# Filter stage's features, places and edge weights in other words of the memory, and loaded beside the last two node tiles of layer 2

## The chip, the cores and the metric

One core of one Trainium2 chip runs the kernel; seven cores are idle. The metric is the device time of one execution in microseconds. Time before: 4578.47 us, the median of 3 runs (4574.04 to 4581.03).

## What is computed

A graph of 6250 nodes (features of 128) and 106250 edges sorted by target goes through three edge-convolution layers and then one continuous-filter convolution. Cut to what matters:

```python
def conv(h, l):                       # three layers, H = 256 hidden
    m = mlp(concat([h[dst], h[src] - h[dst]]), phi_w1[l], ..., phi_w2[l], ...)
    agg = segment_sum(m, dst) / deg
    return mlp(agg, psi_w1[l], psi_b1[l], psi_w2[l], psi_b2[l])

h = relu(conv(x, 0)) + (x @ proj_w + proj_b)
h = relu(conv(h, 1)) + h
x = layernorm(x + conv(h, 2))

# the filter stage; f_ij: 20 features of each edge, rcut_ij: a weight of each edge
h   = x @ W_in2f
Wij = (ssp(f_ij @ W_f1 + b_f1) @ W_f2 + b_f2) * rcut_ij      # ssp(t) = softplus(t) - log 2
agg = segment_sum(h[idx_j] * Wij, idx_i)                     # idx_i = src, idx_j = dst
x   = layernorm(x + ssp(agg @ W_o1 + b_o1) @ W_o2 + b_o2)
```

## The kernel before, in words

The edges are cut into 208 groups of 512 (4 tiles of 128). A round is 4 groups, so there are 52 rounds for each of the three layers and for the filter stage. Every engine runs a program of its own, written out by hand in order; semaphores join them.

**Layers.** GpSimd gathers the source rows of each group from the node table B in DRAM, SP loads the window of 42 nodes of table A that the group's targets lie in (three bf16 parts of each), TensorE spreads the window over the edges with a one-hot matrix, VectorE adds, ScalarE applies relu, TensorE sums the messages into windows and VectorE adds these to `agg`. Five rounds behind the edges each layer also does its nodes, one tile of 128 per round, 49 tiles (0 to 48). The last two tiles, 47 (in `work`) and 48 (in `last_work`, which lies in the buffers of G and in PX), are done behind the last edges in `node_rest` of each engine. In layer 2 a node tile goes: sums (L1134), means on VectorE (`N.mean`), first psi product (`N.u`, L1142), second (L1152), residual and norm with a square root on ScalarE (L848), transpose (L1183), copy (L854), product with W_in2f (L1189), its split into three bf16 parts, the last on VectorE (L1669, which raises `s_hlo`), and the store to the filter table in DRAM by SP (L484, which raises `s_hst` when it lands). ScalarE zeroes the tile's sums (`zero_sums`, L798).

**Filter stage.** For each group SP loads the edge features `fbuf` (20 x 512, in_fT, L601), the window of the filter table (L502, of 128 columns where layers 0 to 2 have 256) and the target places `rel`. TensorE makes the hidden product of the *next* group (`hidden`, L1315), spreads the window (L1335) and makes the filter of this group (L1339, L1343). ScalarE copies the spread rows (L1004) and does the softplus of the next group in four operations (L980, L982, L986, L987). VectorE closes the softplus (L2057), multiplies filter, edge weight `rcut_t` and rows (L2079) and adds a column (L2082). GpSimd then scatters the four tiles of the group to `sorted_messages` in DRAM (L733), where they lie by buckets of 128 source nodes; the places to which they go (`place_i`) were worked out in layer 1 and stored in DRAM. From round 14 (`LAG`) on SP also loads the sorted rows (L616) and TensorE (L1354) and VectorE (L2094, L2108, L2110) sum them with the base of each half group (`node_base`). Behind the last scatter the rest of the sums is done, then the output product and the norm.

**What sets the order at the border of layer 2 and the filter stage.** The SP queue: the stores of tiles 45 to 48 of the filter table, then a wait for all means and zeroings, the loads of `rcut_t` (848 words on 128 partitions), `loc_place_b` (1664 words) and `node_base`, a wait until all 49 stores have landed (`s_hst`), the flag of `any_outside` read into a register (L413; a path for inputs that this data doesn't take), and then per group one feature load, one window, one `rel`; each window reads its base into a register first (L500). TensorE's queue: a wait for the last part of the last tile (`s_hlo`), then `hidden(0)`, `hidden(1)`, the spread of group 0. ScalarE's: the table with exp and ln is loaded behind the last tile (L975); layer 2 uses a table with the square root. VectorE waits for weights, places and bases before its first filter work. The three loaded tensors and the stage's scratch (`a_b`, `e_b`, `l_b`, `sp_b`, `xj_b`) lie in planes 1 and 2 of `agg` [128 x 3 x 6656 words]; `hT`, where the layers keep h, is read last in layer 1, and its first 3096 words hold sorted rows in the filter stage.

Of the kernel before, what the change touches and what calls it, by code (L numbers as in the profile page):

```python
# [21 lines left out]
F32 = mybir.dt.float32  # L22
# [5 lines left out]
P = 128  # L28
# [45 lines left out]
def build(nc, xT, xN, src, dst, rcut, fT, phi_w1, phi_b1, phi_w2, phi_b2, psi_w1, psi_b1, psi_w2,  # L74
          psi_b2, psi_b2_last, proj_w, proj_b, w_in2f, w_f1, b_f1, w_f2, b_f2, w_o1, b_o1, w_o2, b_o2, out):
    ctx = ExitStack()
    with ctx:
# [149 lines left out]
        zone = agg[:, 1:3, :].rearrange("p a n -> p (a n)")  # L227
        part = lambda n, dt=F32: part_of(zone, n, dt)
        fbuf = part(UNROLL * GROUP)[0:RBF, :].rearrange("p (s e) -> p s e", s=UNROLL)
        a_b, e_b, l_b = part(GROUP), part(GROUP), part(GROUP)  # L230
        sp_b = part(2 * GROUP).rearrange("p (s e) -> p s e", s=2)
        xj_b = part(2 * GROUP).rearrange("p (s e) -> p s e", s=2)
        xj_far = part(GROUP)
# [4 lines left out]
        node_base = part(HALVES, I32)  # L238
# [179 lines left out]
        def _(sp):  # L418
# [76 lines left out]

            def load_window(l, g, u):
# [11 lines left out]
            with nc.allow_non_contiguous_dma(reason="rows of a table"):  # L508
# [32 lines left out]
                for l in range(LAYERS):  # L541
# [6 lines left out]
                    with sp.If(any_outside(sp)):  # L548
# [9 lines left out]
                        else:  # L558
                            load_x_rows(0)
                            with sp.Fori(1, NB, 1) as t:  # L560
                                load_x_rows(t)
                                store_filter_rows(t - 1)
                            store_filter_rows(NB - 1)
                    with sp.Else():
# [8 lines left out]
                        else:  # L573
# [9 lines left out]
                            for t in range(LOOPED - 2, NB - 1):  # L583
                                store_filter_rows(t)
# [5 lines left out]

                sp.wait_ge(N.mean, LAYERS * NB)
                sp.wait_ge(N.zero, LAYERS * NB)
                sp.dma_start(rcut_t, rcut).then_inc(s_rcut, 16)
                sp.wait_ge(s_spill, 32)
                sp.dma_start(loc_place_b, route_d).then_inc(s_back, 16)
                sp.dma_start(node_base[0:1, :], base_d).then_inc(s_back, 16)
                def load_f(i, u):
                    g = i * UNROLL + u
                    if isinstance(g, int) and g >= UNROLL:
                        sp.wait_ge(s_Z, g - UNROLL + 1)  # L600
                    sp.dma_start(fbuf[:, u, :], fT[:, bass.ds(g * GROUP, GROUP)]).then_inc(s_f[u], 16)  # L601
# [31 lines left out]
                for u in range(UNROLL):  # L633
                    load_f(0, u)
                    load_window(LAYERS, u, u)
                    load_rel(u + 2, (u + 2) % UNROLL)
                with sp.Fori(1, LAG, 1) as i:
                    filter_loads(i)
# [142 lines left out]
        def _(act):  # L781
# [13 lines left out]
            def zero_sums(l, t):  # L795
                act.wait_ge(N.z, l * NB + t + 1)
                planes = 2 if l < LAYERS - 1 else 1
                act.activation(agg[:, 0:planes, node_tile(t)], zeros[:, 0:1].unsqueeze(1).to_broadcast([P, planes, P]),  # L798
# [1416 lines left out]
```

## Time and profile before

| | us |
|---|---|
| median of 3 runs | 4578.47 |
| the profiled execution | 4575.36 |
| its span in the trace | 4573.6 |
| TensorE busy (matmul) | 3385.4 |
| GpSimd busy | 3239.8 |
| VectorE busy | 2845.2 |
| ScalarE busy | 1637.2 |

All times in the trace count from the start of the span. The three layers take it up to about 3290, the filter stage follows. An engine's row in a timeline gives start, duration, line and operation, and in brackets how long the engine had been idle and for what. The SP queue's rows are the issues of its DMAs, and the duration there is that of the issue, not of the transfer.

### The profile page before, as it was taken

The page shows a single profiled execution, that of the slowest core. Times are in us where ns is not written, and L with a number is a line of the kernel's source. Part 1 is how long each engine was busy: PE and PEld are TensorE (multiplying, and loading weights), DVE is VectorE, ACT ScalarE, POOL GpSimd, SP SyncE. Part 2 cuts the span into 40 slices and gives each one's busy share as a digit, 9 for nine tenths or more (in the row PEclk, how much of TensorE's full clock was granted, in tenths as well). Part 3 has the DMA queues.
Part 4 walks back from the last instruction along what each step waited for, and adds up shares of the span by engine and source line. Part 5 has one row for each costly group of instructions (what it writes and reads, how often), then busy time and mean ns, then how long its engine had stood idle before and what let it go on. Part 6 is the DMA issues. An engine that isn't in the chain of part 4 may idle for free. (4 is left out here: it accounts for less than half of the span.)

```text
span 4573.6 us, 99807 instructions
## 1 busy us (share of the span) xinstructions
PE 3385.4 (74%) x23396; PEld 2823.0 (62%) x23396; DVE 2845.2 (62%) x7939; ACT 1637.2 (36%) x2837; POOL 3239.8 (71%) x3402
## 2 busy tenths in 40 slices
PE   6667777777677777677667676677689888888876
PEld 5666666666566666666556666566555566666664
DVE  5677665656466666666445555555544577777776
ACT  3232232322223323233223223332365565655613
POOL 6777777777677777777677777777577777777720
PEclk8898898899798998998888888888865799999999
DMA  8777777776677777777555555555433566666763
GB/s 257 168 187 185 182 186 185 186 186 176 150 180 182 186 187 181 185 184 184 143 145 152 152 150 152 151 151 151 123 90 92 139 170 166 173 167 167 171 160 98
DMA packets 730807, 752.43 MB, mean 165 GB/s; under 512 B 124399, under 2 KB 632328, under 8 KB 730590
## 3 DMA queue, kind: packets, MB, share of 16 engines
q0 software_dynamic: 146432, 382.32, 30.9%
q1 hardware_dynamic: 474398, 315.72, 29.7%
q10 hardware_dynamic: 109888, 53.39, 4.1%
q8 instruction: 33, 0.54, 0.1%
q14 instruction: 56, 0.46, 0.0%
HBM read 584.33 MB, written 166.72 MB: 164 GB/s over the span
## 5 line engine op out<-in xcount | busy, mean ns | idle before, releaser
L730 POOL DMA_INDIRECT G<-B_table,idx x2496 | 2382.2, 954 | 813.3 <-issue 724.0
L1083 PE MATMUL PO<-hot,M 128*128 128x126 f32 x9984 | 1463.4, 308 | 101.6 <-ACT M L910 98.7
L1083 PEld LDWEIGHTS PO<-hot,M 128*128 128x128 f32 x9984 | 1385.6, 222 | 191.5 <-ACT M L910 131.0
L1786 DVE TENSOR_TENSOR M<-PX,G 128x1024 f32<-128x1024 f32 x624 | 763.5, 1224 | 930.9 <-DMA G<-B_table,idx 852.3
L910 ACT ACTIVATE M<-M 128x1024 f32<-128x1024 f32 x624 | 659.6, 1057 | 1904.7 <-DVE M L1786 1898.4
L733 POOL DMA_INDIRECT sorted_messages<-G,idx x832 | 806.8, 970 | 284.2 <-issue 215.3
L1103 PE MATMUL PX<-A,hotT 126*128 126x256 bf16 x2496 | 421.9, 296 | 369.5 <-DVE M L1786 339.6
L1103 PEld LDWEIGHTS PX<-A,hotT 126*128 126x128 bf16 x2496 | 238.3, 104 | 457.9 <-issue 306.2
L1354 PE MATMUL PT<-M,hT 128*128 128x128 f32 x2496 | 365.1, 293 | 113.0 <-DVE agg L2110 80.6
L1354 PEld LDWEIGHTS PT<-M,hT 128*128 128x128 f32 x2496 | 316.1, 199 | 159.4 <-issue 66.1
L1749 DVE TENSOR_SCALAR hotT<-rel,node_of 126x512 bf16<-126x512 bf16 x834 | 315.5, 378 | 23.7 <-PE PO L1335 14.1
L1768 DVE TENSOR_TENSOR agg<-agg,PO 128x84 f32 (+1 forms) x624 | 158.6, 254 | 257.6 <-issue 167.8
L1315 PE MATMUL PX<-agg,wf 20*128 20x512 f32 x418 | 284.5, 766 | 25.9 <-DMA agg<-in_fT 25.9
L1343 PEld LDWEIGHTS PX<-wf,agg 128*128 128x128 f32 x1664 | 275.3, 235 | 9.5
L1343 PE MATMUL PX<-wf,agg 128*128 128x128 f32 x1664 | 273.2, 319 | 0.0
L1004 ACT ACTIVATE agg<-PO 128x512 f32<-128x512 f32 x208 | 124.2, 597 | 408.1 <-PE PO L1335 405.9
L2079 DVE SCALAR_TENSOR_TENSOR G<-agg,PX 128x128 f32<-128x128 f32 x832 | 231.6, 341 | 3.3 <-PE PX L1343 3.3
L1142 PE MATMUL PX<-node_w,v 128*128 128x128 f32 x576 | 108.2, 316 | 145.5 <-DVE node_w L1604 145.3
L2094 DVE TENSOR_TENSOR M<-PO,hT 128x512 f32<-128x512 f32 x312 | 206.9, 684 | 8.4 <-DMA hT<-sorted_messages 4.5
L1756 DVE TENSOR_TENSOR hot<-iota,dst_f 128x168 f32<-128x168 f32 x626 | 203.5, 325 | 0.0
L2057 DVE SCALAR_TENSOR_TENSOR agg<-PX,agg 128x512 f32<-128x512 f32 x209 | 143.4, 686 | 75.2 <-ACT agg L987 45.0
L1142 PEld LDWEIGHTS PX<-node_w,v 128*128 128x128 f32 x576 | 84.6, 211 | 159.0 <-DVE node_w L1604 159.0
(255 smaller groups left out, 3670.8 us busy)
## 6 DMA issues: line engine op xcount, KB each, us to landing
rel<-relative_targets SPq DMA_DIRECT2D x834, 126.0 KB
hT<-sorted_messages SPq DMA_DIRECT2D x312, 258.0 KB
sorted_messages<-inv ACTq DMA_DIRECT2D x404, 129.0 KB
G<-B_table,idx POOLq DMA_INDIRECT x2496
A<-A_table SPq DMA_DIRECT2D x624, 63.0 KB
A_table<-node_w SPq DMA_DIRECT2D x96, 192.0 KB
sorted_messages<-G,idx POOLq DMA_INDIRECT x832
B_table<-node_w SPq DMA_DIRECT2D x96, 128.0 KB
```

The lines of the kernel that those rows point to most:

```text
L730: pool.indirect_dma_start(out=G[:, u, j * H:(j + 1) * H], out_offset=None, in_=B_d[l][:, :], in_offset=at).then_inc(s_G[u], 16)
L733: pool.indirect_dma_start(out=sorted_d[:, :], out_offset=at, in_=rows[:, u, j, :], in_offset=None).then_inc(s_G[u], 16)
L910: act.activation(M[:, u % 2, :], M[:, u % 2, :], ACT.Relu).then_inc(s_M, 1)
L1083: mm = pe.matmul(PO[:, s, h * WIN3:(h + 1) * WIN3].rearrange("p (r w) -> p r w", r=3), M[:, s, j * H + h * P:j * H + (h + 1) * P], hot[:, ...
L1103: mm = pe.matmul(PX[:, j // 2, (j % 2) * H:(j % 2 + 1) * H], hotT[:, u % 2, j * P:(j + 1) * P], A3[:, u, :], start=True, stop=True)
L1315: pe.matmul(PX[:, s, :], wf1[:, :], fbuf[:, u4, :], start=True, stop=True).then_inc(s_Z, 1)
L1343: mm = pe.matmul(PX[:, 2 + u % 2, j * D:(j + 1) * D], sp_b[:, u % 2, j * P:(j + 1) * P], wf2[:, :], start=False, stop=True, skip_group_che ...
L1354: mm = pe.matmul(PT[:, u % 2, j // 2 * P:(j // 2 + 1) * P], sorted_rows[:, u, j, 0:D], hot128[:, u % 3, j, :], start=(j % 2 == 0), stop=(j ...
L1749: dve.tensor_scalar(hotT[:, u % 2, :], rel[:, u % UNROLL, :], node_of[0:WIN3, :], None, ALU.is_equal).then_inc(s_hotT, 1)
L1786: dve.tensor_tensor(out=M[:, u % 2, :], in0=PX[:, 0:2, :].rearrange("p b f -> p (b f)"), in1=G[:, u, :], op=ALU.add).then_inc(s_add, 1)
L2079: dve.scalar_tensor_tensor(out=rows[:, u, j, 0:D], in0=xj_b[:, u % 2, j * D:(j + 1) * D], scalar=rcut_t[:, t], in1=PX[:, 2 + u % 2, j * D: ...
L2094: dve.tensor_tensor(out=hot128[:, u % 3, :, :], in0=PO[:, 1, 0:P].unsqueeze(1).to_broadcast([P, TILES, P]), in1=sorted_rows[:, u, :, D:ROW ...
```

## The change

Places: `fbuf`, `a_b` and `xj_far` go to `hT` behind the sorted rows; the weights, places, `iota_t` and the rest of the scratch stay in `agg`, in plane 2 alone; `node_base` takes the last words of plane 2. Order: SP issues the first four feature loads, the weights and the places in a new function `first_filter_loads`, between the stores of tiles 46 and 47. The bases are loaded behind the first four windows, with a wait of VectorE's for them at round `LAG`. TensorE waits for `s_hlo` behind its first two hidden products. ScalarE's table load stands behind the square root of tile 48. Layer 2 zeroes two planes of the sums.

```diff
@@ -224,18 +224,20 @@
         ends_last = [ends, ends2][(NB - 1).bit_length() % 2 - 1]
 
         taken[0] = 0
-        zone = agg[:, 1:3, :].rearrange("p a n -> p (a n)")
-        part = lambda n, dt=F32: part_of(zone, n, dt)
-        fbuf = part(UNROLL * GROUP)[0:RBF, :].rearrange("p (s e) -> p s e", s=UNROLL)
-        a_b, e_b, l_b = part(GROUP), part(GROUP), part(GROUP)
+        part = lambda n, dt=F32: part_of(agg[:, 2, :], n, dt)
+        at_f = SLOTS * TILES * ROW
+        fbuf = hT[0:RBF, at_f:at_f + UNROLL * GROUP].rearrange("p (s e) -> p s e", s=UNROLL)
+        a_b, xj_far = (hT[:, at_f + k * GROUP:at_f + (k + 1) * GROUP] for k in (UNROLL, UNROLL + 1))
+        e_b, l_b = part(GROUP), part(GROUP)
         sp_b = part(2 * GROUP).rearrange("p (s e) -> p s e", s=2)
         xj_b = part(2 * GROUP).rearrange("p (s e) -> p s e", s=2)
-        xj_far = part(GROUP)
         rcut_t = part(TABLE)
         loc_place_b = part(2 * EDGE_TILES)
         loc_f, place_i = loc_place_b[:, 0:EDGE_TILES], loc_place_b[:, EDGE_TILES:].bitcast(I32)
         iota_t = part(P)
-        node_base = part(HALVES, I32)
+        assert at_f + (UNROLL + 1) * GROUP <= (NB - 2) * P and taken[0] <= (NB - 2) * P
+        node_base = agg[:, 2, NPAD - HALVES:].bitcast(I32)
+        assert taken[0] <= NPAD - HALVES
 
         rows = G[:, :, 0:TILES * ROW].rearrange("p u (t w) -> p u t w", w=ROW)
         sorted_rows = hT[:, 0:SLOTS * TILES * ROW].rearrange("p (u t w) -> p u t w", u=SLOTS, w=ROW)
@@ -493,6 +495,22 @@
                     if stores and u == 2:
                         store_A_rows(l, i - BEHIND - 2)
 
+            def load_f(i, u):
+                g = i * UNROLL + u
+                if isinstance(g, int) and g >= UNROLL:
+                    sp.wait_ge(s_Z, g - UNROLL + 1)
+                sp.dma_start(fbuf[:, u, :], fT[:, bass.ds(g * GROUP, GROUP)]).then_inc(s_f[u], 16)
+
+            def first_filter_loads():
+
+                sp.wait_ge(N.u, (LAYERS - 1) * NB + NB - 2)
+                for u in range(UNROLL):
+                    load_f(0, u)
+                sp.wait_ge(N.mean, (LAYERS - 1) * NB + NB - 2)
+                sp.dma_start(rcut_t, rcut).then_inc(s_rcut, 16)
+                sp.wait_ge(s_spill, 32)
+                sp.dma_start(loc_place_b, route_d).then_inc(s_back, 16)
+
             def load_window(l, g, u):
                 c = l * GROUPS + g
                 if not (isinstance(c, int) and c < 2):
...
@@ -580,25 +599,15 @@
                                 store_filter_rows(i - BEHIND - 2)
                             load_x_rows(NB - 2)
                             load_x_rows(NB - 1, last_work)
-                            for t in range(LOOPED - 2, NB - 1):
-                                store_filter_rows(t)
+                            store_filter_rows(LOOPED - 2)
+                            store_filter_rows(LOOPED - 1)
+                            first_filter_loads()
+                            store_filter_rows(NB - 2)
                             store_filter_rows(NB - 1, last_work)
                     if l == 1:
                         sp.wait_ge(s_place, 3)
                         sp.dma_start(route_d, loc_place).then_inc(s_spill, 16)
                         sp.dma_start(base_d, node_base_r[0:1, :]).then_inc(s_spill, 16)
-
-                sp.wait_ge(N.mean, LAYERS * NB)
-                sp.wait_ge(N.zero, LAYERS * NB)
-                sp.dma_start(rcut_t, rcut).then_inc(s_rcut, 16)
-                sp.wait_ge(s_spill, 32)
-                sp.dma_start(loc_place_b, route_d).then_inc(s_back, 16)
-                sp.dma_start(node_base[0:1, :], base_d).then_inc(s_back, 16)
-                def load_f(i, u):
-                    g = i * UNROLL + u
-                    if isinstance(g, int) and g >= UNROLL:
-                        sp.wait_ge(s_Z, g - UNROLL + 1)
-                    sp.dma_start(fbuf[:, u, :], fT[:, bass.ds(g * GROUP, GROUP)]).then_inc(s_f[u], 16)
 
                 sp.wait_ge(s_hst, 16 * NB)
                 with sp.If(any_outside(sp)):
@@ -631,9 +640,10 @@
                                 load_rows(i - LAG, k)
 
                 for u in range(UNROLL):
-                    load_f(0, u)
                     load_window(LAYERS, u, u)
                     load_rel(u + 2, (u + 2) % UNROLL)
+                sp.wait_ge(N.mean, LAYERS * NB)
+                sp.dma_start(node_base[0:1, :], base_d).then_inc(s_spill, 16)
                 with sp.Fori(1, LAG, 1) as i:
                     filter_loads(i)
                 sp.wait_ge(s_clear, 16 * CLEARS)
@@ -794,8 +804,7 @@
 
             def zero_sums(l, t):
                 act.wait_ge(N.z, l * NB + t + 1)
-                planes = 2 if l < LAYERS - 1 else 1
-                act.activation(agg[:, 0:planes, node_tile(t)], zeros[:, 0:1].unsqueeze(1).to_broadcast([P, planes, P]),
+                act.activation(agg[:, 0:2, node_tile(t)], zeros[:, 0:1].unsqueeze(1).to_broadcast([P, 2, P]),
                                ACT.Copy).then_inc(N.zero, 1)
 
             def hidden_relu(l, t, w=work):
@@ -889,7 +898,10 @@
                     second_filter_rows(a - 1)
                     zero_sums(l, b)
                     hidden_relu(l, b, last_work)
-                    for step in (deviation, turned_rows, first_filter_rows, second_filter_rows):
+                    deviation(a)
+                    deviation(b, last_work)
+                    act.preload_act_table_set("natural_log_exp_and_others")
+                    for step in (turned_rows, first_filter_rows, second_filter_rows):
                         step(a)
                         step(b, last_work)
 
@@ -968,11 +980,11 @@
                     node_whole(l, 0)
                     with act.Fori(1, NB, 1) as t:
                         node_whole(l, t)
+                    if l == LAYERS - 1:
+                        act.preload_act_table_set("natural_log_exp_and_others")
                 with act.Else():
                     rest_of_layer(l, nodes=True)
                     node_rest(l)
-
-            act.preload_act_table_set("natural_log_exp_and_others")
 
             def softplus_parts(c, s):
 
@@ -1315,8 +1327,6 @@
                 pe.matmul(PX[:, s, :], wf1[:, :], fbuf[:, u4, :], start=True, stop=True).then_inc(s_Z, 1)
 
 
-            pe.wait_ge(s_hlo, NB)
-
             def filter_step(i, u):
                 g = i * UNROLL + u
                 c = LAYERS * GROUPS + g
@@ -1324,6 +1334,8 @@
                     hidden(g + 1, 0, 0, i + 1)
                 else:
                     hidden(g + 1, (u + 1) % 2, u + 1, i)
+                if isinstance(g, int) and g < 1:
+                    pe.wait_ge(s_hlo, NB)
 
                 pe.wait_ge(s_hotT, c + 1)
                 pe.wait_ge(s_win[u], (LAYERS * (GROUPS // UNROLL) + i + 1) * 16)
@@ -2082,7 +2094,7 @@
                 dve.tensor_copy(rows[:, u, :, D], loc_f[:, bass.ds(g * TILES, TILES)]).then_inc(s_prod, 1)
 
             dve.wait_ge(s_rcut, 16)
-            dve.wait_ge(s_back, 32)
+            dve.wait_ge(s_back, 16)
             dve.wait_ge(s_zero, 1 + 2 * CHUNKS)
             dve.wait_ge(N.zero, LAYERS * NB)
             far_filter_rows()
@@ -2125,6 +2137,7 @@
             filter_round(0)
             with dve.Fori(1, LAG, 1) as i:
                 filter_round(i)
+            dve.wait_ge(s_spill, 48)
             filter_round(LAG, 0, first=True)
             with dve.Fori(LAG + 1, ROUNDS, 1) as i:
                 filter_round(i, i - LAG)
```

## Rows read from the trace of the kernel before

**Rows 1.** Page, part 1: busy time of each engine, share of the span, instructions.

```profile
PE 3385.4 (74%) x23396; PEld 2823.0 (62%) x23396; DVE 2845.2 (62%) x7939; ACT 1637.2 (36%) x2837; POOL 3239.8 (71%) x3402
```

**Rows 2.** GpSimd's scatter L733, all: durations ns, first and last start; idle before it.

```profile
L733 POOL DMA_INDIRECT sorted_messages<-G,idx x832: 963/969/1094, 3320.7 to 4382.9; - x167
  issue: 215.3, 705
```

**Rows 3.** Timeline of GpSimd: start us, us, what, idle before it and its releaser.

```profile
3320.70 1.01 POOL L733 DMA_INDIRECT sorted_messages<-G,idx  x1 [27.86 <-DVE G L2082]
3326.51 0.97 POOL L733 DMA_INDIRECT sorted_messages<-G,idx  x1 [0.97 <-DVE G L2082]
...
4370.16 0.97 POOL L733 DMA_INDIRECT sorted_messages<-G,idx  x1 [0.31 <-issue]
```

**Rows 4.** Timeline of TensorE, ScalarE and VectorE ahead of the first scatter.

```profile
3310.31 3.75 PE L1315 MATMUL PX<-agg,wf 20*128 20x512 f32 x4 [8.89 <-DMA agg<-in_fT]
...
3313.99 0.61 PE L1335 MATMUL PO<-A,hotT 126*128 126x128 bf16 x4
...
3314.88 0.59 ACT L1004 ACTIVATE agg<-PO 128x512 f32<-128x512 f32 x1
3315.12 0.69 DVE L2057 SCALAR_TENSOR_TENSOR agg<-PX,agg 128x512 f32<-128x512 f32 x1 [3.83 <-ACT agg L987]
...
3318.11 2.07 PE L1315 MATMUL PX<-agg,wf 20*128 20x512 f32 x2
...
3319.68 0.16 DVE L2082 COPY G<-agg 128x4 f32<-128x4 f32 x1
```

**Rows 5.** Timeline of the SP queue; the event behind its landing wait (L412).

```profile
3291.82 0.35 SPq L484 DMA_DIRECT2D filter_table<-node_w  x1
...
3302.73 0.36 SPq L484 DMA_DIRECT2D filter_table<-G  x1
...
3304.10 0.29 SPq L596 DMA_DIRECT2D agg<-bucket_bases  x1
3305.43 0.35 SPq L601 DMA_DIRECT2D agg<-in_fT  x1
3306.78 0.38 SPq L502 DMA_DIRECT2D A<-filter_table  x1
...
L412 SPq EVENT_SEMAPHORE  x1: 17/17/17, 3304.4 to 3304.4; - x1
```

**Rows 6.** Timeline where layer 1 passes to layer 2: SP queue, then TensorE.

```profile
2235.30 0.40 SPq L502 DMA_DIRECT2D A<-A_table  x1
...
2238.13 1.01 PE L1103 MATMUL PX<-A,hotT 126*128 126x256 bf16 x4 [8.98 <-DMA A<-A_table]
```

**Rows 7.** Stretches: PE, PEld, DVE, ACT, POOL busy us, then clock, DMA share, GB/s.

```profile
3290.00:3300.00 10.00, 3.86 (x16) 3.08 (x15) 5.58 (x25) 2.73 (x11) 0.24 (x1) 0.79 0.03 11
3305.00:3310.00 5.00, 0.00 (x0) 0.00 (x0) 0.00 (x0) 0.00 (x0) 0.00 (x0) 0.50 0.78 276
3370.00:3380.00 10.00, 9.21 (x31) 5.38 (x30) 4.30 (x15) 5.93 (x10) 7.73 (x8) 0.50 0.37 95
4120.00:4140.00 20.00, 14.10 (x75) 10.20 (x74) 10.24 (x33) 8.40 (x14) 14.47 (x16) 0.83 0.63 172
4240.00:4260.00 20.00, 18.11 (x115) 12.74 (x113) 16.38 (x51) 13.09 (x22) 15.35 (x16) 1.00 0.73 174
```

**Rows 8.** Timeline of TensorE and ScalarE at the end of the node work.

```profile
3300.63 0.80 PE L1189 MATMUL PT<-win2f,G 128*128 128x128 f32 x2
...
3299.05 0.28 ACT L854 ACTIVATE node_w<-PX 128x128 f32<-128x128 f32 x1 [1.30 <-PE PX L1183]
3300.30 0.28 ACT L854 ACTIVATE G<-PX 128x128 f32<-128x128 f32 x1 [0.77 <-PE PX L1183]
3302.39 1.28 ACT L975 ACT_TABLE_LOAD   x1
```

**Rows 9.** ScalarE's zeroing L798: durations ns min/median/max, and its forms.

```profile
L798 ACT ACTIVATE agg<-zeros x147: 292/405/416, 203.8 to 3291.4; 128x256 f32 x90, 128x128 f32 x45, 128x256 f32<-128x256 f32 x8, 128x128 f32<-128x128 f32 x4
```

More of the change, by code:

```diff
@@ L582, in _ @@
                             load_x_rows(NB - 1, last_work)
-                            for t in range(LOOPED - 2, NB - 1):
-                                store_filter_rows(t)
+                            store_filter_rows(LOOPED - 2)
+                            store_filter_rows(LOOPED - 1)
+                            first_filter_loads()
+                            store_filter_rows(NB - 2)
                             store_filter_rows(NB - 1, last_work)
```

## The prediction

> **What bounds the kernel now.** I read the page first: PE, POOL and DVE are each busy 62 to 74% of the span [rows 1], so shares alone decide nothing. The filter stage is the last quarter of the run, and I asked for GpSimd's scatter in it, L733: 832 of them of 0.969 us, the first at 3320.7, the last at 4382.9 [rows 2]. That is 1062.2 us for 831 steps. With the 0.30 us of issue that stands ahead of each [rows 2] a step is 0.969 + 0.30 = 1.27; at 1.274, the spacing of undisturbed ones (ten steps from 4370.16 to 4382.90 are 12.74 [rows 2, 3]), 831 steps are 1059. So in 1062 us GpSimd lost only some 3 us to waits. The reader is to see that the filter stage is a train of scatters at GpSimd's own pace, 5.10 us per group of four, and that what stands behind its last one (4573.6 − 4383.9 = 190 us of sums, output product and norm) hangs on that last one. A stage of this kind starts when its first scatter starts, so **the place to look is the gap ahead of 3320.70**, where GpSimd waits 27.86 us for VectorE's L2082 [rows 3].
>
> Back from that scatter: VectorE's product for group 0 ends with L2082 at 3319.68; in its queue that stands behind the softplus of group 1 (L2057), and this behind ScalarE, which copied the rows of group 0 (L1004) at 3314.88 and then did its four operations for group 1; ScalarE and TensorE both started late, TensorE at 3310.31 after 8.89 us of waiting for the load of the edge features in_fT [rows 4]. The SP queue shows why the features are late: the table's last store goes out at 3302.73, the edge weights (128 partitions of 848 words, 424 KB), the places (1664 words, 832 KB) and the node bases follow, the last of these at 3304.10, the first features only at 3305.43, the first window of the filter table at 3306.78 [rows 5]. While these 1.26 MB move, the DMA engines are 78% busy at 276 GB/s [rows 7].
>
> **The change part by part.**
>
> *The loads moved ahead of the last two stores.* SP issues the store of tile 46 at 3291.82, and its next one (tile 47) only when VectorE is done with that tile near 3302.3 [rows 5]. What the new loads wait for is behind them by then: the means and first psi products of tiles up to 46, without which that store could not be, and the places stored in layer 1. Six issues of some 0.4 us, 2.4 us in all, end near 3294.5. GpSimd, ScalarE and TensorE queue nothing behind SP here; the only things queued behind these six are the stores of tiles 47 and 48, at 3302.3 and 3302.73. The DMA engines are 3% busy from 3290 to 3300 [rows 7]. 1256 KB plus 160 KB of features at 276 GB/s are 5.1 us, so everything has landed near 3299.5, some 3 us ahead of the store of tile 47. Cost nothing; if that cover were gone, both stores and all below would slip by what the loads overrun.
>
> *TensorE and ScalarE start early.* The first two L1315 no longer stand behind the wait for the table. The last filter product L1189 ends near 3301.4 [rows 8]; the granted clock was 0.50 of full, 1.2 GHz, in the idle stretch behind it [rows 7], so I take the slow duration: 3.75 us for both groups [rows 4], done near 3305.2. From the first L1315 to VectorE's L2057 for group 0 it was 3315.12 − 3310.31 = 4.8 us [rows 4], so that comes near 3306.2. All of that lies inside the wait for the table's window, below, so its 3.75 us leaves the path entirely.
>
> *What is late next: the window.* TensorE's L1335 for group 0 needs the window of the filter table, and that needs the last store to have landed. The table is finished where it was. The store is issued at 3302.73; the instruction after its landing wait (L412) runs at 3304.4 [rows 5], so it landed by 3304.4, in at most 1.67 us. Before, SP was issuing until 3304.39 anyway, so the wait may have been shorter. From there SP reads the flag of the If, 1.04 us (3304.39 to 3305.43), and the window's base, 1.00 us (end of the load at 3305.78 to 3306.78) [rows 5]. In the changed kernel both remain and the 0.35 us of the feature load between them goes: window out at 3304.39 + 1.04 + 1.00 = 3306.43. The trace of before doesn't show how long this window takes to reach TensorE, since TensorE was busy. The nearest row is the same line one layer earlier: out at 2235.30, TensorE's first L1103 at 2238.13, 2.83 us [rows 6]. That window had twice the bytes (256 columns, not 128) in as many rows, so 2.83 is the upper end; the lower is the 1.67 of the store. I take 2.83, since it is the same line and kind of transfer. L1335 then starts at 3309.26.
>
> *From there to the first scatter.* L1335 takes 0.61 at the slow clock [rows 4], so L1004 starts near 3309.9. From L1004's start to the first scatter the trace has 3320.70 − 3314.88 = 5.82 us [rows 3, 4]; it is ScalarE's copy and softplus of group 1, VectorE's L2057 and four L2079, and GpSimd's start. TensorE's part for group 0, which now follows L1335 directly, ends near 3312 and isn't in the way. First scatter at 3309.87 + 5.82 = 3315.7: **5.0 us earlier**.
>
> *The second group.* GpSimd stood 0.97 us ahead of the second group of four, 0.67 more than its issue [rows 3], because TensorE's third L1315 (3318.11, 2.07 us at the slow clock) and L1335 came late [rows 4]. In the new order TensorE has nothing left of groups 0 and 1 but their products; working the same durations forward, VectorE finishes group 1 near 3319.6, and GpSimd can take it at 3320.5, while its first four last until 3315.7 + 5.1 = 3320.8. The stall goes: **0.6 us**. Sum: 5.0 + 0.6 = 5.6 us.
>
> *Small edits.* The zeroing of sums in layer 2 takes two planes instead of one: 0.292 us becomes 0.405 [rows 9], 49 times 0.11 us on ScalarE, which is idle for two thirds of the run [rows 1] and in layer 2 waits for VectorE ahead of each relu of messages; the last of them, near 3291.4, stands in front of a wait for tile 48's psi product. Nothing. The load of the node bases follows the first windows and is wanted 260 us later. Moving features and scratch to other words changes neither shapes nor queues.
>
> *The table load moved up.* The load of ScalarE's table (1.28 us, now at 3302.39, off the path [rows 8]) goes behind the square root of tile 48. ScalarE idled 1.30 us between that square root and its next instruction, L854 at 3299.05 [rows 8]. 1.28 fits with nothing to spare: cost 0. The bound on the other side: no row shows an instruction right behind a table load. If ScalarE stays shut for as long again as the load, 1.3 us, L854 of tile 47 slips from 3299.05 to 3300.4 and that of tile 48, two short copies later, from 3300.30 [rows 8] to 3300.9, and the table with it, by 0.6 to 0.7. The Trainium skill, page "ScalarE: Activation LUTs", section "What ACT_TABLE_LOAD costs", states just this: 1283 ns of load and some 1380 ns of drain at every switch. The load's row agrees with the first figure; no row here can show the second. By that rule the saving would be 4.9 us and not 5.6.
>
> **The rivals.**
>
> A. *As above, 5.6 us saved*: for it the 3 us of slack in the whole train, which leave little room for the shift to be eaten.
>
> B. *ScalarE is shut longer than the load's own row*: the mechanism and 0.7 us of the paragraph above; saving 4.9. For it: nothing in the trace contradicts it.
>
> C. *More than 5.6.* The window lands in 1.7 us and the store's landing was not what held SP (0.35 more): 1.1 + 0.35 + 5.6 = 7.1; if the remaining 2.4 us of the train's waits also went, 9.5. Against: those waits lie scattered up to 4380 and depend on nothing moved.
>
> D. *Nothing gained.* The loads do not land early (the wait order or the queue holds them), or something I have not seen gates the first products; the train then starts at 3320.7 and the time stays. Against: 10 us of idle queue and idle DMA engines.
>
> E. *Slower.* GpSimd is the bound by a thin margin. From 3370 to 3380 TensorE at clock 0.50 is busy 9.21 of 10 us; from 4240 to 4260 at 1.00 it is busy 18.11 of 20 with the sums in it. With this load half the clock makes TensorE the bound. The row 4120 to 4140, clock 0.83, a third of it at the lower level, has GpSimd busy 14.47 where 15.2 is its pace: about 0.95 us lost per 6.7 us at the lower level [rows 7]. If the earlier start of TensorE shifted the stretches of low clock into the second part, 9.2 + 5.6 = 14.8 us would have to be lost, that is over 100 us more at half clock. Then some 4590. Against: after 3600 such stretches are short, and nothing in the second part changes but its start.
>
> **How the numbers follow.** The profiled execution took 4575.36 us, of which 4573.6 is span and 1.8 lies around it. 4575.36 − 5.6 = 4569.8. The median of the three runs, 4578.47, is 3.1 above the profiled one, and that is what will be compared: 4578.47 − 5.6 = 4572.9. A measurement of this kernel can tell about 0.2%, 9.2 us, from no change. A and B lie within it (0.12% and 0.11%), D too; C only at its far end. Chances: A 0.45, B 0.22, C 0.17 (a third of it beyond 9.2 us), D 0.11, E 0.05. The three runs of before spread by 7 us, so a measured median of A or C can by itself fall beyond 0.2% at times; I add 0.06 for that. Faster 0.12, same 0.83, slower 0.05. The range takes C's 9.5 at the lower end, 4569.0 with 2 us of spread below it, and D with 1.5 us of spread at the upper: 4567.0 to 4580.0.
>
> **What would show each step.** Right: in_fT issues from about 3292.2, all six before 3295; L1315 at about 3301.4; the first window near 3306.4, L1335 near 3309.3, the first scatter near 3315.7, no wait of 0.97 ahead of the fifth; 1062 us, or 0.6 less, to the last scatter; 190 us behind it. Rival B shows as L854 of tile 47 some 1.3 us behind the end of the table load. C shows as L1335 less than 2.3 us behind its window. E shows as a train of over 1070 us beside more windows at clock 0.50. Wrong I'd be most of all if L1335 or the softplus of group 0 waited for something that I take as done.

## The result, and the profile after

| | before | changed |
|---|---|---|
| median, us | 4576.73 (19 runs) | 4570.72 (19 runs) |
| profiled execution | 4575.36 | 4566.36 |
| its span | 4573.6 | 4564.6 |

The ratio is 0.9985, 95% interval 0.9978 to 0.9991: faster by 0.15%, 6.0 us between the medians. Forecast were 5.6 us and 4572.9. The two profiled executions differ by more, 9.0 us. The gap ahead of the scatters shows which part of that is the change. The timeline of the changed kernel's SP queue there:

```profile
3289.52 0.35 SPq L486 DMA_DIRECT2D filter_table<-node_w  x1
3289.91 1.48 SPq L502 DMA_DIRECT2D hT<-in_fT  x4
3291.44 0.35 SPq L510 DMA_DIRECT2D agg<-in_rcut  x1
3291.83 0.43 SPq L512 DMA_DIRECT2D agg<-places_and_nodes  x1
3299.97 0.34 SPq L486 DMA_DIRECT2D filter_table<-node_w  x1
3300.42 0.38 SPq L486 DMA_DIRECT2D filter_table<-G  x1
3303.79 0.40 SPq L520 DMA_DIRECT2D A<-filter_table  x1
```

The last store goes out at 3300.42, not 3302.73 [rows 5]: 2.3 us of the 9.0 were won in the three layers, which the change does not touch except for one ScalarE operation. That is spread between executions; a later profile of this same kernel had the store at 3308.70. From here on times are therefore taken from an event inside the border. All six loads are out 7.7 us ahead of the next store. The timelines of TensorE, ScalarE, VectorE and GpSimd of the changed kernel:

```profile
3299.04 3.78 PE L1327 MATMUL PX<-hT,wf 20*128 20x512 f32 x4
...
3300.10 0.29 DVE L1681 TENSOR_TENSOR G<-PT,G 128x128 bf16<-128x128 f32 x1 [0.15 <-ACT G L875]
...
3303.87 0.69 DVE L2069 SCALAR_TENSOR_TENSOR agg<-PX,agg 128x512 f32<-128x512 f32 x1 [2.36 <-ACT agg L999]
...
3305.74 0.58 PE L1347 MATMUL PO<-A,hotT 126*128 126x128 bf16 x4 [2.92 <-DMA A<-filter_table]
...
3306.36 0.60 ACT L1016 ACTIVATE agg<-PO 128x512 f32<-128x512 f32 x1 [2.63 <-PE PO L1347]
...
3311.17 0.16 DVE L2094 COPY G<-agg 128x4 f32<-128x4 f32 x1
...
3312.20 1.01 POOL L743 DMA_INDIRECT sorted_messages<-G,idx  x1 [21.65 <-DVE G L2094]
...
3317.48 0.96 POOL L743 DMA_INDIRECT sorted_messages<-G,idx  x1 [0.30 <-issue]
...
3324.46 0.97 POOL L743 DMA_INDIRECT sorted_messages<-G,idx  x1 [0.92 <-issue]
```

Where TensorE waited 8.89 us for the features [rows 4], L1327 now runs behind the last filter product, and the engine waits for the window instead, 2.92 us. From there the pattern of [rows 4] is unchanged: from ScalarE's copy to the first scatter 3312.20 − 3306.36 = 5.84 us, before 5.82. All scatters of the changed kernel:

```profile
L743 POOL DMA_INDIRECT sorted_messages<-G,idx x832: 964/969/1106, 3312.2 to 4373.8; - x167
```

SP's check of `any_outside` in the changed kernel: the event of its own wait (L414), the register load behind it (L415), and what SP waited for there:

```profile
L414 SPq EVENT_SEMAPHORE  x1: 17/17/17, 3300.8 to 3300.8; - x1
L415 SPq TENSOR_LOAD <-outside_i x1: 443/443/443, 3302.1 to 3302.1; - x1
...
SPq L415 <- DMA filter_table<-G: 1.2, 1, 1.2
```

The register load starts when the last store has landed: 3302.1 − 3300.42 = 1.7 us behind the start of its issue. The two reads, of the flag and of the window's base, take from there to 3303.79, 1.7 us more.

First to last scatter is 4373.8 − 3312.2 = 1061.6 us (before 1062.2), and 190.8 us lie behind the last (before 190.7). So the ledger of the 9.0 us is: 2.3 ahead of the last store, 3302.73 to 3320.70 against 3300.42 to 3312.20 = 18.0 − 11.8 = 6.2 at the border, 0.6 in the train, −0.1 behind it. The change is worth 6.2 + 0.6 − 0.1 = 6.7 us in this pair, of which the 0.6 may be chance (the trains listed below differ by more), and 6.0 by the medians.

### The profile page after: what moved, and what is told of

Same layout as the page of the kernel before. It is cut to its first block, busy times and chain, and to the rows that moved or that the text cites. A ratio compares the mean times of both kernels' runs of the same rounds, so it can differ in the third digit from the quotient of the medians.

```text
span 4564.6 us, 99806 instructions
## 1 busy us (share of the span) xinstructions
PE 3407.2 (75%) x23396; PEld 2846.4 (62%) x23396; DVE 2847.4 (62%) x7939; ACT 1644.5 (36%) x2837; POOL 3240.1 (71%) x3402
## 4 chain that ended last, share of the span: by engine, by line
POOL 35%; issue 28%; DMA 13%; DVE 9%; PE 8%; DVEq 3%; ACT 2%; POOLq 1%; SPq 0%; ACTq 0%
POOL G L740 30%; DMA G<-B_table,idx 9%; POOL sorted_messages L743 5%; DMA sorted_messages<-G,idx 3%; PE PX L1327 2%; PE PX L1355 1%; DVE M L2106 1%; PE PT L1366 1%; DVE agg L2120 1%; DVEq L2113 1%; DVE G L2091 1%; PE PO L1095 1%; DVE M L1798 1%; DVE hot L1768 1%; DVEq L1774 1%
## 5 line engine op out<-in xcount | busy, mean ns | idle before, releaser
L1095 PEld LDWEIGHTS PO<-hot,M 128*128 128x128 f32 x9984 | 1400.2, 224 | 177.9 <-ACT M L922 118.2
L1327 PE MATMUL PX<-hT,wf 20*128 20x512 f32 x418 | 288.3, 775 | 16.4 <-DMA hT<-in_fT 16.4
L1173 PE MATMUL PX<-w,node_w 128*128 128x256 f32 x192 | 76.8, 487 | 152.8 <-DVE node_w L1636 95.3
```

The source lines that it names most:

```text
L1095: mm = pe.matmul(PO[:, s, h * WIN3:(h + 1) * WIN3].rearrange("p (r w) -> p r w", r=3), M[:, s, j * H + h * P:j * H + (h + 1) * P], hot[:, ...
L1327: pe.matmul(PX[:, s, :], wf1[:, :], fbuf[:, u4, :], start=True, stop=True).then_inc(s_Z, 1)
```

## The experiments

Two measures are used: the **gap**, from the start of VectorE's last part of tile 48 (the last L1669 of before, L1681 of the changed kernel) to the first scatter, and the same to the **20th** scatter, which takes in the waits of the train's first groups. The gap expected was often missed by a wait that came a group later, and the second measure shows it. The event in the kernel before:

```profile
3302.41 0.29 DVE L1669 TENSOR_TENSOR G<-PT,G 128x128 bf16<-128x128 f32 x1 [0.15 <-ACT G L866]
```

Gap, 20th scatter and train (first to last scatter) are in us and come from one profiled execution each, whose spread the lines "changed, again" and "e9" show. The last column is the ratio of the times of all runs of a kernel, 10 to 19 of them, to those of before.

| kernel | gap | to 20th | train | time over before, interval |
|---|---|---|---|---|
| before | 18.3 | 43.5 | 1062.2 | |
| changed | 12.1 | 37.1 | 1061.6 | 0.9985 (0.9978 to 0.9991) |
| changed, again | 12.0 | 37.0 | 1061.2 | 0.9982 (0.9973 to 0.9991) |
| e1 loads late | 17.3 | 43.5 | 1064.0 | 1.0001 (0.9992 to 1.0010) |
| e2 loads alone | 12.0 | 36.2 | 1061.7 | 0.9986 (0.9977 to 0.9995) |
| e3 features early | 13.6 | 39.6 | 1062.0 | 0.9993 (0.9983 to 1.0002) |
| e4 features late | 16.4 | 40.8 | 1061.6 | 0.9989 (0.9980 to 0.9999) |
| e5 reads ahead of landing | 10.8 | 35.8 | 1062.9 | 0.9984 (0.9975 to 0.9993) |
| e6 windows early | 9.4 | 35.6 | 1066.4 | 0.9984 (0.9975 to 0.9993) |
| e7 loads between | 18.1 | 43.1 | 1062.2 | 1.0000 (0.9990 to 1.0009) |
| e8 reads ahead of store | 10.6 | 34.9 | 1060.4 | 0.9984 (0.9975 to 0.9993) |
| e9 = e6 again | 9.4 | 35.6 | 1065.5 | 0.9982 (0.9973 to 0.9991) |

**The unaltered kernel once more.**

> The changed kernel once more, unaltered, for comparison on the same chip. Gap (start of VectorE's last part of tile 48 to first scatter) 12.1 within 0.3; first to last scatter 1061.7 within 1; time 0.15% under before.

All three figures came out: gap 12.0, train 1061.2, ratio 0.9982.

**The two halves of the new order, apart.** The new places in memory stay in every kernel from here on. First the new order of TensorE and ScalarE with the old queue of SP:

```diff
                             store_filter_rows(LOOPED - 1)
-                            first_filter_loads()
                             store_filter_rows(NB - 2)
...
+                sp.wait_ge(N.mean, LAYERS * NB)
+                sp.dma_start(rcut_t, rcut).then_inc(s_rcut, 16)
+                sp.wait_ge(s_spill, 32)
+                sp.dma_start(loc_place_b, route_d).then_inc(s_back, 16)
+                sp.dma_start(node_base[0:1, :], base_d).then_inc(s_spill, 16)
                 sp.wait_ge(s_hst, 16 * NB)
...
                 for u in range(UNROLL):
+                    load_f(0, u)
                     load_window(LAYERS, u, u)
```

> The measure is the gap: from the start of VectorE's last part of tile 48 (the last of the two L1669 of before, L1681 of the changed kernel) to the first scatter. Before 3320.70 - 3302.41 = 18.3 us, changed 3312.20 - 3300.10 = 12.1 us. This kernel is the changed one with SP's queue as it was (weights, places and bases behind the last store, features behind the landing wait); TensorE's and ScalarE's new order stays. My theory, the early loads are the cause: gap 18.3 within 0.4, time that of before within 0.05%. Rival, TensorE's place ahead of the wait for the table is worth something by itself: gap 1.4 to 3.8 us shorter than before.

The time is that of before. The gap, 17.3, missed the expected 18.3: the features reached TensorE 3.9 us behind their issue and not 4.9. That microsecond did not last; waits of 0.96 and 1.60 us in the next groups bring the 20th scatter to 43.5, the figure of before. TensorE's place ahead of the wait for the table is worth nothing while its data is late, and the new places alone bring nothing either. Then the other half:

```diff
                     deviation(b, last_work)
-                    act.preload_act_table_set("natural_log_exp_and_others")
...
+            act.preload_act_table_set("natural_log_exp_and_others")
...
-                if isinstance(g, int) and g < 1:
-                    pe.wait_ge(s_hlo, NB)
...
+            pe.wait_ge(s_hlo, NB)
             hidden(0, 0, 0, 0)
```

> The other half: early loads and new places as in the changed kernel, but TensorE waits for the table ahead of its first hidden product and ScalarE loads its table behind the last tile, as before. My theory, the window is what comes last: the two hidden products start about 1.4 us later (near the last part's end instead of behind the last filter product), end 3.8 us on and still lie ahead of the spread L1347; gap 12.1 within 0.3, time that of the changed kernel, 0.13 to 0.15% under before. Rival, TensorE's and ScalarE's order is needed: gap 13.5, about 1.4 us of the gain lost.

The timeline of TensorE in this kernel (here L1326 and L1344 are hidden product and spread):

```profile
3305.56 3.75 PE L1326 MATMUL PX<-hT,wf 20*128 20x512 f32 x4 [1.38 <-issue]
3310.66 0.59 PE L1344 MATMUL PO<-A,hotT 126*128 126x128 bf16 x4 [1.36 <-DMA A<-filter_table]
```

Measured from the last part of tile 48 the hidden products start 1.5 us later than in the changed kernel. They end at 3309.3, and TensorE still stands idle for 1.36 us ahead of the window. Gap 12.0, ratio 0.9986: the loads alone are the whole gain. TensorE's and ScalarE's new order costs nothing and brings nothing at this point.

**The loads, apart.** Which of them: the 160 KB of features that TensorE waits for, or the 1256 KB ahead of the window in the queue? e3 leaves weights and places behind the last store:

```diff
                 for u in range(UNROLL):
                     load_f(0, u)
-                sp.wait_ge(N.mean, (LAYERS - 1) * NB + NB - 2)
-                sp.dma_start(rcut_t, rcut).then_inc(s_rcut, 16)
-                sp.wait_ge(s_spill, 32)
-                sp.dma_start(loc_place_b, route_d).then_inc(s_back, 16)
...
+                sp.wait_ge(N.mean, LAYERS * NB)
+                sp.dma_start(rcut_t, rcut).then_inc(s_rcut, 16)
+                sp.wait_ge(s_spill, 32)
+                sp.dma_start(loc_place_b, route_d).then_inc(s_back, 16)
                 sp.wait_ge(s_hst, 16 * NB)
```

> Only the four feature loads are early; weights and places (1256 KB) go out behind the last store as before. Theory that the 1256 KB hold up what is queued behind them: the window, which reached TensorE 1.95 us behind its issue in the changed kernel, takes 4.5 to 5 us (the features of before took 3310.31 - 3305.43 = 4.9), gap about 15. Rival, a small load slips past the large ones: window 2 to 2.5 us, gap 12.1 to 12.6.

From the timelines of SP, TensorE and VectorE in this kernel:

```profile
3309.32 0.40 SPq L516 DMA_DIRECT2D A<-filter_table  x1
...
3312.78 0.58 PE L1347 MATMUL PO<-A,hotT 126*128 126x128 bf16 x4 [4.44 <-DMA A<-filter_table]
...
3313.08 0.29 DVE L2134 COPY PO<-agg 128x128 f32<-128x128 f32 x1 [7.17 <-issue]
```

The window was spread at 3312.78, 3.46 us behind its issue: 1.5 us more than in the changed kernel, between the theory's 4.5 to 5 and the rival's 2 to 2.5. The large loads had gone out 2.9 us ahead of it, so part of them was through. VectorE, which waits for the places ahead of its first copy (L2134), came to it at 3313.08, just as late; that holds up the second group, while the first still follows the window. Gap 13.6, short of the expected 15, but waits of 0.75 and 1.40 us in the next groups make the 20th scatter 2.5 us later than in the changed kernel. Large loads do hold up a small one behind them; by how much depends on what is left of them. e4 leaves the features behind:

```diff
-                for u in range(UNROLL):
-                    load_f(0, u)
                 sp.wait_ge(N.mean, (LAYERS - 1) * NB + NB - 2)
...
                 for u in range(UNROLL):
+                    load_f(0, u)
                     load_window(LAYERS, u, u)
```

> Only weights and places are early; the features of group u go out just ahead of window u, as before. Theory, the features are a chain of their own: first one out where the window was, 2 us to TensorE, the second one out 2.1 us behind it, its hidden product 1.9 us, and only then the spread of group 0: gap 12.1 + 3.2 = 15.3. Rival, only the window counts: it goes out 0.35 us later, gap 12.5.

TensorE in this kernel:

```profile
3309.45 2.04 PE L1326 MATMUL PX<-hT,wf 20*128 20x512 f32 x2 [5.81 <-DMA hT<-in_fT]
3312.53 2.07 PE L1326 MATMUL PX<-hT,wf 20*128 20x512 f32 x2 [1.03 <-DMA hT<-in_fT]
3314.53 0.61 PE L1346 MATMUL PO<-A,hotT 126*128 126x128 bf16 x4
```

The features are a chain of their own, as expected, and 1.1 us dearer than I put it: those of group 1 took 2.79 us from issue to TensorE (those of group 0: 1.90). By the 20th scatter the late features cost 3.7 us and the late large loads 2.5; the sum is 6.2 of the 6.4 us between before and changed. By the gap it is 4.3 and 1.5, 5.8 of 6.2. Each figure is from one execution, so that the sums agree within some tenths of a us says no more than that the two parts make up nearly all of it.

**The cover taken away.** The six loads one place later:

```diff
-                            first_filter_loads()
                             store_filter_rows(NB - 2)
+                            first_filter_loads()
                             store_filter_rows(NB - 1, last_work)
```

> The changed kernel with the six loads one place later: between the stores of tiles 47 and 48, so that their cover is gone. Theory, the loads hold the last store up twice, by 2.3 us of issues and by 1.4 MB ahead of it: gap 12.1 + 2.3 + 3 to 3.5 = 17.4 to 17.9, the gain all but gone. Rival, the store isn't held up by the bytes ahead of it: gap 14.4 or less.

```profile
3306.55 0.33 SPq L486 DMA_DIRECT2D filter_table<-node_w  x1
3306.93 1.48 SPq L502 DMA_DIRECT2D hT<-in_fT  x4
3308.45 0.35 SPq L510 DMA_DIRECT2D agg<-in_rcut  x1
3308.85 0.43 SPq L512 DMA_DIRECT2D agg<-places_and_nodes  x1
3309.32 0.43 SPq L486 DMA_DIRECT2D filter_table<-G  x1
3316.44 0.40 SPq L520 DMA_DIRECT2D A<-filter_table  x1
```

Gap 18.1, time ratio 1.0000. The store goes out 2.3 us later than it could, and from store to window it is 7.1 us instead of 3.4, since its landing now lies behind 1.4 MB. The hidden products, too, start only when the features are there, 2.4 us behind the last part, but they end long before the window is there, for which TensorE then waits 5.58 us. The same loads, one store further on in the queue, are worth nothing. This is the price of the cover to which the prediction had put no number.

**What is late next.** e5 reads the flag and the base of window 0 before it waits for the landing:

```diff
-                sp.wait_ge(s_hst, 16 * NB)
                 with sp.If(any_outside(sp)):
+                    sp.wait_ge(s_hst, 16 * NB)
...
                 b = sp.value_load(base_i[0:1, bass.ds(g, 1)], min_val=0, max_val=NODES)
+                if landed is not None:       # 16 * NB, for window 0 of the filter stage
+                    sp.wait_ge(s_hst, landed)
```

> The changed kernel, with SP reading the flag of the If and the base of window 0 ahead of the wait for the landing of the last store, not behind it. My theory, the chain store, landing, flag, base, window is what is late: the two reads were 1.04 and 1.00 us; gap 12.1 - 2.0 = 10.1, time some 2 us under the changed kernel. Rival, something else already ends at the same point (TensorE's hidden products, ScalarE's softplus of group 0, weights or places): gap 11 to 12.1.

Gap 10.8, 1.3 us better and not 2.0. Window 0 went out 2.11 us behind the store's start: 0.38 of issue and 1.73 of the two reads, with the landing now hidden behind them. The time, ratio 0.9984, can't be told from that of the changed kernel, so the 2 us that were expected of it are not shown. So in e8 I moved the base's read out in front of the last two stores, where SP is idle, and let the first windows go out without the flag being read behind the landing:

```diff
                             first_filter_loads()
+                            base = window_base(0)          # the read that load_window made
                             store_filter_rows(NB - 2)
                             store_filter_rows(NB - 1, last_work)
+                            sp.wait_ge(s_hst, 16 * NB)
+                            first_windows(base)            # the four windows and rel, without the flag
```

> The changed kernel, with the base of window 0 read before SP waits for the last two tiles and the flag not read again ahead of the first four windows (SP is in that branch already), so that between the landing of the last store and window 0 nothing is left. In the kernel that read them behind the store but ahead of the landing wait the two reads took 1.73 us in series with the store's issue and hid the landing; window 0 went out 2.11 us behind the store's start, not 3.37. My theory: the landing is by 1.33 us (3.37 less 1.04 and 1.00), so window 0 goes out about 1.4 us behind the store's start; gap (start of VectorE's last part of tile 48 to first scatter) 12.1 - 2.0 = 10.1; TensorE and ScalarE are ready just before. Rival, the landing takes 1.7 to 2 us: window 0 at 1.8 to 2.1, gap 10.5 to 10.8, no better than the one before.

```profile
3303.69 0.38 SPq L486 DMA_DIRECT2D filter_table<-G  x1
3305.55 0.40 SPq L528 DMA_DIRECT2D A<-filter_table  x1
```

The rival's figures came: window 0 1.86 us behind the store, gap 10.6. The split of the 3.37 us from which I expected 1.4 was wrong: it took the two reads at their durations of before, 1.04 and 1.00, and left 1.33 for the landing. The rows of the changed kernel above have 1.7 for the landing and 1.7 for the reads behind it. The event L412 at 3304.4 [rows 5] isn't the landing's: it stands for the flag's own wait, as L414 does, which in the changed kernel comes 1.3 us ahead of the landing. But in the kernel before the register load follows it at once:

```profile
L413 SPq TENSOR_LOAD <-outside_i x1: 457/457/457, 3304.5 to 3304.5; - x1
```

So the store had landed by then, 1.8 us behind its start at the latest. To the 20th scatter this kernel is the shortest of all, 34.9 us, 2.2 less than the changed one. By its time, ratio 0.9984, it can't be told from the changed kernel (0.9982 to 0.9985). Last, the window off the path altogether (the first four lie in rows stored long before; that holds for this data and is not secured in general):

```diff
                 sp.dma_start(loc_place_b, route_d).then_inc(s_back, 16)
+                sp.wait_ge(s_hst, 16 * (NB - 2))
+                for u in range(UNROLL):
+                    load_window(LAYERS, u, u)
+                    load_rel(u + 2, (u + 2) % UNROLL)
...
+                if isinstance(g, int) and g == 2:
+                    dve.wait_ge(s_hst, 16 * NB)
```

> The changed kernel with the first four windows and target places loaded early too, behind the places and ahead of the store of tile 47 (they lie in the rows of the first tiles). It takes the window off the path altogether. My theory: then TensorE's two hidden products at half clock and ScalarE's softplus of group 0 are last; the copy L1016 starts near 3303.75 of the changed kernel's trace instead of 3306.36 and the first scatter follows 5.84 us later, gap 9.5. Rival, the loads' issues (four bases read at 1.8 us each) delay the last stores or collide with them: gap 12 or more. Rival, softplus 0 is not in the way: gap under 9.

```profile
3311.00 0.62 ACT L1001 ACTIVATE agg<-agg 128x512 f32<-128x512 f32 x1
3311.51 0.59 ACT L1018 ACTIVATE agg<-PO 128x512 f32<-128x512 f32 x1
```

Gap 9.4 (9.5 expected): ScalarE's copy (L1018) now follows its softplus of group 0 without idle time. But GpSimd then waited 0.96 us ahead of the fifth scatter, as in [rows 3], and 1.61 us 13.5 us behind the first, so that the 20th comes at 35.6, behind e8. The train was 1066.4 us. Was that the start's doing?

> The kernel with the first four windows loaded early, once more. Its first scatter came 2.7 us sooner behind the last part than in the changed kernel, but its train from first to last scatter took 1066.4 us, not 1061.7. If the start itself causes that: again waits of 0.9 to 1.6 us near 5.8 and 13.5 us behind the first scatter, and a train over 1063.5. If it was chance: train 1061 to 1063, as in the others.

The two waits came again, 0.96 and 1.59, and the train was 1065.5 us. The first is worth 0.66 and the second 1.3 over the usual 0.30, together 2.0; the changed kernel has 0.6 of waits there, too. So 1.3 of the 4 to 5 us by which this train is longer come from the start; the rest lies in waits at changing places and longer scatters, and isn't settled. By its time, 0.9984 and 0.9982, this kernel can't be told from the changed one.

## Why the prediction was right, and where its terms were off

**What bounds it.** Right. In twelve profiles the first scatter came 9.4 to 18.3 us behind the last part, and the train behind it took 1060 to 1066 us with 190 to 191 us behind that. In the changed kernel what the start gains the end gains. It isn't a rule for every start: in e6 and e9 the first scatter came 2.7 us sooner than in the changed kernel, but the train was 4 to 5 us longer.

**The moved loads at no cost.** Right, with the cover as the reason: e7 shows 6 us as its price.

**TensorE and ScalarE off the path.** Right that their work lies inside the wait for the window. What e2 adds is that their reordering wasn't needed for that.

**The window is next.** Right, and this is the term that was mis-sized: from window to spread I took 2.83 us from layer 2 [rows 6], where the window has twice the bytes; it is 3305.74 − 3303.79 = 1.95, near the other end of my range (1.67). And from the store to window 0 it was 3.37 us, not 3.70: the two reads took 1.7 us, not 2.04, and the landing the 1.7 that it was put at. Together 1.2 us: the first scatter came 6.2 us earlier, not 5.0. The Trainium skill, page "DMA: Bandwidth & Descriptors", section "Anatomy of one DMA — SWDGE (gpsimd) path", puts a transfer that GpSimd issues at 2.0 us fixed plus its bytes at 436 GB/s. The transfers here are SP's, so it is only a neighbour to compare with. By that the window would take an estimated 2.1 us, and it reached TensorE in 1.95, which agrees; the store would take an estimated 2.2, and it landed in 1.7, which is less. The 1.4 MB in front of e7's store are an estimated 3.3 us more by it, where from store to window 3.7 more were measured, though the first of these loads went out 2.4 us ahead of the store.

**The second group's stall.** Right: 0.97 became 0.30. But a wait ahead of the tenth scatter, 0.57 before, became 0.92 [changed kernel, 3324.46], in both profiles of it; e2, e4 and e8 don't have it. It took back 0.35 of the 0.67, so with rounding and small differences the gain to the 20th scatter is 6.4. The wait goes with TensorE's clock. The second pair of hidden products behind the first spread, in the changed kernel and in e2:

```profile
3313.06 2.07 PE L1327 MATMUL PX<-hT,wf 20*128 20x512 f32 x2
...
3318.03 1.13 PE L1326 MATMUL PX<-hT,wf 20*128 20x512 f32 x2
```

The granted clock was 0.50 (1.2 GHz) there in the changed kernel and 1.00 (2.4 GHz) in e2. In the eight profiles where this pair took 2.07 us the tenth scatter waited 0.91 to 1.61; in the kernel before it took 1.24 and the scatter waited 0.57; in e2, e4 and e8 it took 1.12 to 1.13 and there was no wait. That holds in all twelve profiles, but how the pace of TensorE reaches this one scatter isn't shown. The prediction had the second group right and did not follow the slow clock on to the tenth scatter.

**The table load and rival B.** B fell. ScalarE in the changed kernel:

```profile
3295.47 1.28 ACT L903 ACT_TABLE_LOAD   x1
3296.76 0.28 ACT L863 ACTIVATE node_w<-PX 128x128 f32<-128x128 f32 x1
```

The copy starts 0.01 us behind the load. Five more profiles have 0.01 to 0.02; in four it is 0.14 to 0.15, where the transpose that it reads took 0.47 to 0.48 us and not 0.33 and ended later. The Trainium skill, page "ScalarE: Activation LUTs", section "What ACT_TABLE_LOAD costs", has 1283 ns of load, which the 1.28 us here agrees with, and some 1380 ns of drain at each switch to another set, of which these ten profiles, where a copy follows, have at most 0.15 us; the measurement decides.

**The other rivals.** C, a faster window, is what happened in part. D is what e1 and e7 look like. E didn't come: no train of the changed kernel was longer than before's (1061.6 and 1061.2 against 1062.2).

**The time.** 4572.9 forecast, 4570.72 measured, inside 4567.0 to 4580.0 and within 0.2% of before, the outcome to which the prediction gave 0.83. The median of before moved from 4578.47 (3 runs) to 4576.73 (19), which the forecast had as its base; the difference of 6.0 us is to be set against 5.6. That these two are so close is in part luck: the first scatter gained 1.2 us more than forecast and the tenth gave 0.35 back, and the interval of the ratio, 0.22 to 0.09%, is 10 to 4 us wide, so that the time alone tells neither B's 4.9 nor C's 7.1 from 5.6. It is the rows of the border that bear the mechanism out.

## What to carry to other kernels

When one engine runs a long train at its own pace, look only at what stands in front of its first step, and list what each queue still does there; here one DMA queue held 1.4 MB of data that had been ready long before. To send it some 10 us earlier took a new place in the queue and, for the weights, new words: the old ones took in words of tile 48's sums. A load moved into an idle stretch must be out, and through, before the next small transfer that others wait for: one store further on in the queue all of the gain was gone. And measure such a change from an event inside the border, since the start of the border alone moved by 8 us between executions of one kernel.

## What the runs showed that was not expected

- A store of 96 KB landed about 1.7 us behind its issue with the queue free, and an estimated 5.4 us behind it (7.1 less 1.7 for the reads, in e7) with 1.4 MB in front.
- A register read by SP cost 0.8 to 1.0 us on the path, so the flag and the base together, 1.7 us in the changed kernel, cost as much as the landing of the store; reads placed behind a store and ahead of its landing wait hide the landing, not themselves.
- A start that comes sooner can be taken back in part by the train's own first waits: of the 2.7 us that e6's first scatter gained on the changed kernel, 1.5 were left at the 20th.
